# Second tile's x turned two units later, and the order of a tile's first gate and up matmuls

**Profile.** The page is one execution under the profiler, slowest core; times in us unless marked ns, Lnnn a source line. Parts: engine busy times, 40 slices in busy tenths (PEclk is TensorE's granted clock), DMA queues, the critical chain, the costliest instruction groups (busy, mean ns, idle before and its releaser), DMA issues.

```text
span 195.9 us, 3954 instructions; the slowest of 8 cores (193.4 to 195.9 us)
## 1 busy us (share of the span) xinstructions
PE 186.8 (95%) x1416; PEld 156.6 (80%) x1416; DVE 126.0 (64%) x238; ACT 124.5 (64%) x328; POOL 81.8 (42%) x109
## 2 busy tenths in 40 slices
PE   7759999999999999999999999999999999899993
PEld 7226767988799898979989898897987778688992
DVE  0152675478986299999898986777875349523323
ACT  3033745489999648747665969897888944544441
POOL 1120134234143032322728895793964491233230
PEclk9979999999999999999999999999999999999999
DMA  5899999993194039239208607104411000000101
GB/s 160 196 300 285 271 320 315 298 325 132 27 276 184 0 104 301 80 104 271 110 2 237 248 0 245 47 0 149 149 41 48 22 0 3 2 3 0 57 0 54
DMA packets 14195, 26.27 MB, mean 134 GB/s; under 512 B 1568, under 2 KB 8480, under 8 KB 13152
## 3 DMA queue, kind: packets, MB, share of 16 engines
q1 hardware_dynamic: 13936, 25.50, 42.2%
q10 hardware_dynamic: 144, 0.26, 0.6%
q0 software_dynamic: 96, 0.26, 0.4%
HBM read 24.24 MB, written 0.52 MB: 126 GB/s over the span
## 4 chain that ended last, share of the span: by engine, by line
PE 88%; DMA 4%; DVE 2%; ACT 1%; SPq 1%; issue 1%; DVEq 0%; ACTq 0%
PE ps L890 24%; PE ps L846 23%; PE ps L974 10%; PE ps L835 7%; PE ps L857 6%; PE ps L824 5%; PE ps L879 5%; PE ps L988 5%; DMA m_gu<-in_wqkv 4%; PE ps L867 2%; PE ps L901 1%; ACT by_sin L489 1%; DVE by_cos L588 1%; SPq L314 0%; DVE c_t L749 0%
## 5 line engine op out<-in xcount | busy, mean ns | idle before, releaser
L370 POOL TENSOR_TENSOR q_rot<-by_cos,by_sin 128x512 f32<-128x512 f32 x16 | 22.4, 1402 | 32.4 <-DVE by_sin L592 32.4
L489 ACT ACTIVATE by_sin<-ps 64x512 f32<-64x512 f32 x32 | 18.9, 592 | 12.3 <-PE ps L846 12.0
L381 POOL TENSOR_SCALAR m_gu<-tern,signs 128x176 f16<-128x176 f16 x32 | 25.7, 819 | 0.0
L974 PEld LDWEIGHTS ps<-c_t,m_gu 128*128 128x128 f16 x352 | 21.2, 98 | 3.7 <-issue 0.5
L453 ACT ACTIVATE probs<-ps,neg_max 128x64 f32<-128x64 f32 x64 | 19.2, 313 | 7.3 <-DVE neg_max L616 7.1
L890 PE MATMUL ps<-wo_hi,o_hi 128*128 128x512 f32 x56 | 23.7, 422 | 0.0
L974 PE MATMUL ps<-c_t,m_gu 128*128 128x128 f16 x352 | 22.9, 219 | 0.3 <-DVE c_t L749 0.3
L375 POOL TENSOR_TENSOR probs<-probs,row_inv 128x256 f32<-128x256 f32 x16 | 9.8, 612 | 31.1 <-DVE row_inv L633 31.1
L846 PE MATMUL ps<-xr_hi,wq_hi 128*128 128x256 f32 x128 | 22.0, 294 | 0.8 <-DVE by_cos L588 0.8
L890 PE MATMUL ps<-wo_hi,o_lo 128*128 128x512 f32 x56 | 22.1, 394 | 0.0
L597 DVE TENSOR_TENSOR wq_lo<-raw,wq_hi 128x1024 fp32r<-128x1024 f32 x16 | 21.4, 1339 | 1.0 <-ACT wq_hi L483 0.8
(11 more groups left out here) (121 smaller groups left out, 380.8 us busy)
## 6 DMA issues: line engine op xcount, KB each, us to landing
raw<-in_wqkv SPq DMA_DIRECT2D x7, 1280.0 KB, 10.7
wo<-in_wo SPq DMA_DIRECT2D x8, 1024.0 KB, 7.4
m_gu<-in_wqkv SPq DMA_DIRECT2D x8, 256.0 KB, 8.3
raw<-in_wqkv SPq DMA_DIRECT2D x2, 512.0 KB, 8.5
h_hi<-in_w_gu SPq DMA_DIRECT2D x1, 704.0 KB, 14.9
h_lo<-in_w_gu SPq DMA_DIRECT2D x1, 704.0 KB, 17.1
raw<-tern_d SPq DMA_DIRECT2D x32, 22.0 KB, 2.1
acc<-in_x SPq DMA_DIRECT2D x1, 512.0 KB, 7.6
```

Source lines behind the costliest of these rows:

```text
L370: pool.tensor_tensor(q_rot[n % Q_BUFS][:, :, :, :].rearrange("p b h q -> p h b q"), by_sequence(by_cos[n % 2][:, :, :]), by_sequence(by_si ...
L381: pool.tensor_scalar(m_gu[:, w, kt, :, k, :], tern[w][:, (2 * kt) ^ k, :, :], signs[:, kt * OCT + k:kt * OCT + k + 1], 1.0, ALU.mult, ALU. ...
L489: ins = act.activation(by_sin[n % 2][b:b + 64], q_ps[a:a + 64], ACT.Copy, scale=Q_SCALE)
L974: ins = pe.matmul(gu_ps[m % GU_RING][w], m_gu[:, w, k, c, :, :].rearrange("p a d -> p (a d)"), part[:, k, at], start=(k == 0 and part is x ...
```

**Old kernel.**

- time, median of 3 runs: 198.21 us (197.98 to 199.56)
- the profiled execution's own time: 197.71 us
- its span on the slowest core (core 5): 195.9 us (cores: 193.4 to 195.9 us)
- TensorE busy: 186.8 us, 95% of the span
- VectorE / ScalarE / GpSimd busy: 126.0 / 124.5 / 81.8 us
- TensorE's share of the chain that ended last: 88%

**Computes.**

```python
x = x + attention(layernorm(x), ctx, ctx)        # 32 sequences of 64 rows, 512 columns; 32 heads
def ffn(x):                                      # on layernorm(x), 256 rows on each core
    gate = oct_ternary_linear(xp, w_gate)
    up = oct_ternary_linear(xp, w_up)
    h = silu(gate) * up                          # 8 x 170 columns, padded to 8 x 176
    return oct_ternary_linear(hp, w_down)
x = x + ffn(layernorm(x))
```

**Patch.** The turn of the second tile's x, with the rounding and the subtraction that follow it on ScalarE and VectorE, moves from behind the fifth unit (index 4) to behind the seventh (index 6). And in the first unit of each tile the 16 matmuls of gate and up are issued in another order: gate with `x_hi`, up with `x_hi`, gate with `x_lo`, up with `x_lo`, where it was both parts for gate and then both for up. In the other ten units the order stays.

```diff
--- before.py
+++ after.py
@@ -52,7 +52,7 @@
 WARM_UP = 8
 HELD = 12
 UNITS = TILES * CHUNKS
-TURN_UNIT = 4
+TURN_UNIT = 6
 ROOT_SEED, ROOT_STEPS = 0x5F3759DF, 4
 DOWN_UNIT = CHUNKS - 1 + BACK
 FFN_SUM_SLOTS, FFN_MEAN_SLOT = (2, 2, 3), 4
@@ -965,15 +965,17 @@
 
             def gate_up(m):
                 at, c = unit(m)
-                for w, free, done in ((0, silu_ready, gate_done), (1, hid_ready, up_done)):
-                    at_least(pe, free, m - GU_RING + 1)
-                    for part in (x_hi, x_lo):
-                        if w == c == 0 and part is x_lo:
-                            pe.wait_ge(x_lo_ready, m // CHUNKS + 1)
-                        for k in range(KT):
-                            ins = pe.matmul(gu_ps[m % GU_RING][w], m_gu[:, w, k, c, :, :].rearrange("p a d -> p (a d)"),
-                                            part[:, k, at], start=(k == 0 and part is x_hi), stop=(k == KT - 1 and part is x_lo))
-                    ins.then_inc(done, 1)
+                both = [(0, x_hi), (0, x_lo), (1, x_hi), (1, x_lo)]
+                for w, part in both if c else both[::2] + both[1::2]:
+                    if part is x_hi:
+                        at_least(pe, (silu_ready, hid_ready)[w], m - GU_RING + 1)
+                    elif w == c == 0:
+                        pe.wait_ge(x_lo_ready, m // CHUNKS + 1)
+                    for k in range(KT):
+                        ins = pe.matmul(gu_ps[m % GU_RING][w], m_gu[:, w, k, c, :, :].rearrange("p a d -> p (a d)"),
+                                        part[:, k, at], start=(k == 0 and part is x_hi), stop=(k == KT - 1 and part is x_lo))
+                    if part is x_lo:
+                        ins.then_inc((gate_done, up_done)[w], 1)
 
             def down(m):
                 at, c = unit(m)
```

**Effect.** Faster: a run takes 0.59% less time than it did.

The kernel takes 197.65 us (median of 22 runs), where the kernel before took 198.75 us in the same rounds. The ratio is 0.9941, with a 95% interval of 0.9923 to 0.996. At 198.75 us that is 1.17 us less, between 0.8 and 1.5. (Some executions take about a tenth longer, with a lower clock on one die; the ratios here leave them out.)

A forecast was written before the change was run, and what follows sets the result against it. TensorE was taken to bound the feed-forward part. Savings of 0.22 + 0.74 = 0.96 us, with perhaps 0.1 more from the turn, gave 197.2 us, 1.0 below 198.21, range 196.6 to 197.8.

The forecast's parts named there:

- the wait at the turn: Second tile's turn: TensorE, through at 167.10, idles 0.74 us until VectorE ends the normalization; the move saves this.
- the turn itself: Stalled second turn took 0.49 us to the next matmul, the first tile's unstalled turn 0.35; may add 0.1 us.
- the new order in the first unit: First feed-forward unit: up's four rounded-part matmuls issue inside the wait for VectorE's subtraction, so 0.22 us leaves the path.
- a wait that stays: First unit: TensorE's wait for the remainder of x, from matmuls issued at 161.78 until VectorE's subtraction is through at 162.41.
- the order alone: First unit: its 0.22 us alone would only lengthen the second turn's wait, as VectorE works without pause from 161.66 to 167.80.
- no new wait: After the moved turn: TensorE arrives about 169.5, long after the normalization's end at 167.80, so both savings should survive.
- the nearest one in the seventh unit: Wait for the fourth unit's hidden product: VectorE makes it at 167.70, TensorE asks at about 168.63, 0.6 us remain.
- The bunched work behind the normalization: Rival, units six to eight: TensorE waits some 1.3 us for VectorE's and ScalarE's bunched products; kernel 198.5 us; no chance given.
- the two waits: First unit's wait for the remainder of x and the second tile's turn: 0.22 + 0.74 = 0.96 us saved.

**Why the prediction was right.**

The main cause of the gain: TensorE, which takes its matmuls in program order, stood 0.74 us in front of the second tile's turn until VectorE had ended the normalization of x, and no longer does. The measure is the stretch from the end of the first tile's turn to the last 14 down matmuls. The turn moved alone shortened it from 30.05 to 29.26 us. Leaving the turn in place and taking two of the four steps of the reciprocal root out of VectorE's chain gave the same 29.26 us. The other 0.22 us came from the new order of the first unit's matmuls, once the turn had moved.

Point by point:

- The forecast put 0.74 us on the wait at the turn and up to 0.1 us on the turn itself. Together they measured 0.79 us, with the turn moved alone. The wait's size was right. The 0.1 us was too much: the turn takes 0.49 us when TensorE has stood in front of it and 0.44 us when it has not. The 0.35 us read at the first tile's turn is not its price here. Three projection matmuls of 512 columns follow there, down matmuls here; why that makes a difference was not tried.
- It put 0.22 us on the new order in the first unit, four matmuls taken into a wait that stays. With both parts the stretch is 29.04 us, with the turn alone 29.26: 0.22. Sixteen matmuls in 0.89 us are 56 ns each, at a granted clock of 1.00, the level of 2.4 GHz, and four of them are the 0.22 us. The Trainium skill, "TensorE: Matmul & The Clock Gate", section "Wait — 56ns, not 53.3ns?", gives 55.6 ns from start to start for 128 columns at that level; the trace agrees.
- It said that the order alone would only lengthen the wait at the turn. With the order alone the stretch stayed at 30.04 us, and the wait grew from 0.74 to 0.97 us. So the two parts do not add up as single gains: 0.79 and nothing alone, 1.01 together. The order pays only once the turn no longer catches what it saves.
- It said that no new wait would take the place of the old one. None did. The forecast saw the nearest one in the seventh unit, which needs the fourth unit's hidden product, with 0.6 us to spare. After the change that unit starts at 168.92, and VectorE makes the product from 167.98 to about 168.3, 0.6 us earlier. But the wait stands ahead of the unit's last eight matmuls, those of up, so by estimate another 0.45 us were to spare: that margin was put too small, to no effect. The bunched work behind the normalization delayed nobody, even with the turn only one unit later.
- The forecast was 1.0 us, 0.96 from the two waits and a little for the turn. The stretch gave 1.01 and the timed ratio 1.17, with an interval of 0.8 to 1.5. The difference of 0.16 us from the stretch lies inside that interval, and no trace shows a second source. The forecast time of 197.2 us was 0.45 low mainly because it started from the 198.21 us of three runs; over 22 runs the kernel before took 198.75.

TensorE's order is what makes a late input so dear. With the order of gate and up alone changed, TensorE stood for 0.97 us before the turn, while the down matmuls and the sixth unit's, which do not need the turned x, stood behind it. The Trainium skill, "TensorE: Matmul & The Clock Gate", section "Step-by-step: what each phase is for", says that weight loads may be pulled ahead but matmuls stay in program order; for the matmuls the trace agrees.

One reading of the chain of before would have led to a wrong sum. Between the first subtraction and the root steps that chain runs over TensorE (core 5):

```profile
162.41 3.54 PE ps L974 x60
...
165.96 0.35 DVE by_cos L794
```

By that reading TensorE held VectorE's third product, and 0.22 us saved ahead of it would have shortened the normalization's way as well. But the 60 matmuls reach to the end of the fourth unit, and the third product needs the third unit's only. Those had started by about 164.9, an estimate from 44 matmuls of 56 ns behind 162.41. VectorE's own previous root step ended at 165.93, so VectorE's own queue set the start at 165.96. The chain names the matmuls only because their end, 165.95, is the later of the two by 0.02 us. The chain of the kernel with the new order alone, where TensorE is 0.22 us earlier, shows it plainly: all of it from the first subtraction to the normalization is VectorE's, and takes 6.13 us where it took 6.14.

**What to carry to other kernels.**

When a matmul engine waits at one point for a chain on another engine, look for where in the queue that work is really needed, and put it just past the point at which the chain ends; here the turned x was not needed until six units behind the turn's old place, and one unit of delay was enough (0.42 us to spare). Work saved ahead of such a wait is worth nothing until the wait is gone, so test the parts alone and together. Read a change of half a per cent in a stretch that both kernels share, on all cores, and not in spans: the stretch repeats within 0.02 us, while the same core's span was 1.2 us longer with the faster kernel, in an execution whose granted clock was 0.83 to 0.89 between 20 and 40 us.

**What was not expected.**

The first tile's normalization, the same VectorE instruction on 128x512 values, takes very different times in the traces. It ran 0.55 us on core 0 of before and 0.99 us on core 0 after, and 1.20 us on core 4 after:

```profile
154.64 3.33 POOL L394 TENSOR_SCALAR m_down<-raw,signs 128x704 f16<-128x704 f16 x4
...
157.05 1.20 DVE L641 TENSOR_SCALAR normed<-acc,mean_var,rstd 128x512 f32<-128x512 f32 x1
...
158.30 0.42 PEld L901 LDWEIGHTS ps<-ident,normed 128*128 128x128 f32 x4 [0.43 <-DVE normed L641]
```

In that place GpSimd expands the down weights, in operations of 0.85 us. The second tile's normalization, at which GpSimd is all but idle, took 0.54 or 0.55 us on all eight cores of all six kernels read here. That looks as if the expansion were the cause, but the first normalization begins while the expansion runs on all eight cores of all six kernels, and on eight of these 48 it still took 0.55 us, all of it inside the expansion. On one of them, core 7 of before, the normalization ran from 158.54 to 159.09, and the GpSimd operation that began at 158.76 was the longer one, 1.04 us and not 0.85. So it may be that now one engine is held up and now the other, but no run took GpSimd's work away or moved it, and the cause stays open. On core 4 the late end made TensorE's weight loads wait 0.43 us at the first turn, ahead of the stretch measured here, so none of it is in the 1.01 us.
